# Averaging the next pair's group mean behind the second round's normalisation of the bases

## The diff under test

On VectorE the group mean is used behind the normalisation of the second round, and the affine step behind the making of the next bases. On TensorE the averaging is issued behind the last quarter of the second convolution.

```diff
 # VectorE, slot()
                 if lp:
                     pg_lo(p, 1)
+                if em:
+                    normalise(t, 1)
                 if gn:
                     group_x(g)
-                if em:
-                    normalise(t, 1)
+                if cv:
+                    stats_x1(0, 1, 1)
+                if lp:
+                    pg_lo(p, 2)
+                if em:
+                    next_bases(t, 1)
                 if gn:
                     affine_x(g)
-                if cv:
-                    stats_x1(0, 1, 1)
-                if lp:
-                    pg_lo(p, 2)
-                if em:
-                    next_bases(t, 1)
                 if cv:
                     add_x(a, 0, 3, t - 1)
 # TensorE, slot()
                 if em:
                     square_norms(t, 1)
+                if cv:
+                    conv2(a, 3, None)
                 if gn:
                     average_x(g)
-                if cv:
-                    conv2(a, 3, None)
```

More of the change, by code:

```diff
@@ L1107, in slot @@
                     pg_lo(p, 1)
-                if gn:
-                    group_x(g)
                 if em:
@@ L1112, in slot @@
                 if gn:
-                    affine_x(g)
+                    group_x(g)
                 if cv:
@@ L1119, in slot @@
                     next_bases(t, 1)
+                if gn:
+                    affine_x(g)
                 if cv:
```

## The computation

```python
def _gn(v, G=32, eps=1e-05):
    g = v.reshape(B_, G, C_ // G, H_, W_)
    m = jnp.mean(g, axis=(2, 3, 4), keepdims=True)
    s = jnp.var(g, axis=(2, 3, 4), keepdims=True)
    return ((g - m) / jnp.sqrt(s + eps)).reshape(v.shape)

# first block, on _gn(x)
x = einsum('oc,bchw->bohw', conv1_w, x) + conv1_b
m = mu
for _ in range(3):
    z = softmax(x_t @ m, axis=2)
    z_ = z / (EPS + z.sum(axis=1))
    m = _l2norm(xf @ z_, axis=1)
rec = relu(m @ z.transpose(0, 2, 1))
x = x0 + bn(einsum('oc,bchw->bohw', conv2_w, rec))

# second block, on v = _gn(x)
g_x, theta_x, phi_x = conv1x1(g), conv1x1(theta), conv1x1(phi)
y = (theta_x @ phi_x / N) @ g_x
x = x + bn(conv1x1_w(y)) + v
```

## Where the time went without the edit

| | before |
|---|---|
| median of 3 runs | 668.57 us (668.47 to 670.22) |
| profiled execution, its own time | 671.44 us |
| span of its profile | 669.5 us |
| TensorE matmul (PE) busy | 543.5 us, 81% |
| VectorE (DVE) busy | 518.8 us, 77% |
| ScalarE (ACT) busy | 372.9 us, 56% |
| GpSimd (POOL) busy | 158.3 us, 24% |
| mean granted clock of TensorE | 0.944 of full speed |

### Profiler output for the unedited kernel

One profiled execution on the slowest core, in us unless ns is written; L12 is line 12 of the kernel. 1 busy time (PEld: TensorE's weight loads), 2 busy tenths in 40 slices (PEclk: granted clock), 3 DMA queues, 4 the chain that ended last, 5 costly groups with the idle time before them and its releaser, 6 DMA issues. The chain is left out here.

```text
span 669.5 us, 17825 instructions
## 1 busy us (share of the span) xinstructions
PE 543.5 (81%) x7434; PEld 369.2 (55%) x7434; DVE 518.8 (77%) x1393; ACT 372.9 (56%) x564; POOL 158.3 (24%) x99
## 2 busy tenths in 40 slices
PE   0254657588999899989998899889997998899886
PEld 0143545355576566656765666666665675444543
DVE  5657759867889887988799888889898888867532
ACT  4414626563686567854885388637774524455242
POOL 0600400151205220430235021602061200221120
PEclk9996658788999899998999999999999899999889
DMA  6660190174018700790049204940293004201012
GB/s 261 89 227 1 26 275 18 64 128 188 2 32 185 259 2 3 199 295 13 2 159 242 106 2 142 192 174 2 59 204 119 2 6 154 95 32 64 32 63 95
DMA packets 80240, 70.53 MB, mean 105 GB/s; under 512 B 67616, under 2 KB 67616, under 8 KB 80032
## 3 DMA queue, kind: packets, MB, share of 16 engines
q1 hardware_dynamic: 80160, 69.39, 37.0%
HBM read 35.83 MB, written 16.78 MB: 79 GB/s over the span
## 5 line engine op out<-in xcount | busy, mean ns | idle before, releaser
L410 POOL TENSOR_TENSOR x_l<-x,x_h 128x1024 f16<-128x1024 f32 x32 | 68.9, 2154 | 86.1 <-ACT x_h L537 84.8
L428 POOL TENSOR_TENSOR x_l<-xs,x_h 128x1024 f16<-128x1024 f32 (+1 forms) x32 | 69.0, 2171 | 77.3 <-ACT x_h L524 77.3
L529 ACT ACTIVATE x<-x,gshift,gscale 128x1024 f32<-128x1024 f32 x32 | 39.5, 1234 | 57.4 <-DVE gshift L863 57.4
L999 DVE SCALAR_TENSOR_TENSOR pg_l<-ps,pg_h 128x512 f16<-128x512 f32 x64 | 43.7, 683 | 34.2 <-ACT pg_h L477 34.1
L477 ACT ACTIVATE pg_h<-ps 128x512 f16<-128x512 f32 x64 | 37.7, 595 | 52.6 <-PE ps L1234 52.6
L1228 PE MATMUL ps<-wpg_h,x_h 128*128 128x256 f16 x256 | 63.0, 284 | 0.0
L1228 PE MATMUL ps<-wpg_l,x_h 128*128 128x256 f16 x256 | 62.3, 282 | 0.0
L1228 PE MATMUL ps<-x_h,a_h 128*128 128x512 f16 x128 | 49.1, 384 | 6.0 <-DVE a_h L1022 5.9
L404 POOL TENSOR_TENSOR rstd<-gv,minus_half 128x2 f32<-128x2 f32 x16 | 11.2, 698 | 170.8 <-DVE gv L827 170.8
L1228 PE MATMUL ps<-mp_h,x_h 128*128 128x32 f16 x768 | 42.0, 178 | 10.2 <-ACT x_h L524 8.9
L1228 PE MATMUL ps<-rec_h,w2t_h 128*128 128x512 f16 x128 | 49.1, 384 | 0.9 <-DVE x L991 0.6
(11 more groups left out here) (229 smaller groups left out, 1506.2 us busy)
## 6 DMA issues: line engine op xcount, KB each, us to landing
image<-x_dram SPq DMA_DIRECT2D x16, 1024.0 KB, 7.4
xres<-x_dram SPq DMA_DIRECT2D x16, 1024.0 KB, 6.7
out_dram<-pack SPq DMA_DIRECT2D x16, 512.0 KB, 6.2
out_dram<-ob SPq DMA_DIRECT2D x16, 512.0 KB, 4.3
pack<-pack_dram SPq DMA_DIRECT2D x1, 1280.0 KB, 12.0
pack<-pack_dram SPq DMA_DIRECT2D x1, 939.0 KB, 5.3
xt_h<-x_h SPq DMA_TRANSPOSE x16, 5.1
xt_l<-x_l SPq DMA_TRANSPOSE x16, 5.1
```

Of the source, the lines that this page charges most:

```text
L410: nc.gpsimd.tensor_tensor(x1l[:, i, ct, :], x1[:, i, ct, :], x1h[:, i, ct, :], ALU.subtract).then_inc(pool_gn2.sem, 1)
L428: nc.gpsimd.tensor_tensor(xl[:, k, 0:n], xs[:, k, 0:n], xh[:, k, 0:n], ALU.subtract).then_inc(pool_gn1.sem, 1)
L529: nc.scalar.activation(x1[:, i, ct, :], x1[:, i, ct, :], ACT.Identity, bias=gshift2[:, ct:ct + 1], scale=gscale2[:, ct:ct + 1]).then_inc(a ...
L999: nc.vector.scalar_tensor_tensor(pl[:, 2 * j:2 * j + 2, :].rearrange("p t c -> p (t c)"), ps[:, 4 + j % 2, :], S_PHI / (S_XN * S_W), ph[:, ...
```

## A guess before measuring

VectorE and ScalarE, in fixed orders and waiting on each other, were taken to bound full slots, both feeding TensorE (81% busy). 5 x 1.9 = 9.5 us, a fifth absorbed, gave +7.5, hence 676.0 us, range 670.0 to 680.5.

## Timing with the edit

The kernel now needs 2.9% more time.

| | before | after |
|---|---|---|
| median | 669.08 us (668.33 to 670.22, 6 runs) | 690.95 us (684.58 to 692.93, 6 runs) |
| ratio, 95% interval | | 1.0291 (1.0261 to 1.0320), slower |
| profiled execution, its own time | 671.44 us | 692.93 us |
| span of its profile | 669.5 us | 691.1 us |
| PE, DVE, ACT busy | 543.5, 518.8, 372.9 us | 552.1, 523.5, 371.8 us |

The ratio puts the change at 0.0291 x 669.08 = 19.5 us slower. The two runs of after at 684.6 and 684.9 us had a mean granted clock of 0.955 on TensorE, the other four, at 690.9 to 692.9 us, 0.931 to 0.945. The mean over a whole execution hides where the clock falls: it is 0.944 in the profile before and 0.943 in the one after, as the first pair's slot, from its first normalisation to the next pair's, ran at 0.67 before (57.73 us) and at 0.88 after (57.88 us), with no gain in time.

What follows compares the result with a forecast made beforehand.

Steps and rivals of the forecast that it cites:

- the wait for the mean only becomes a wait for the root: VectorE, second round: with the mean behind the normalisation, its 1.40 us wait is replaced by one for the inverse root.
- 0.17 was the bound: VectorE, second round: normalisation can start at most 0.17 us earlier, since the inverse root ends only at 334.43.
- the next bases come about 0.35 us late: VectorE: the mean's 0.67 us enters before the scaled bases, the affine pair's 0.3 leaves; bases move from 338.40 to 338.75.
- the shift, pg_h and pg_l slip by about 2.6, 1.96 and 1.9 us: ScalarE's next-image normalisation waits for the shift until 339.95; pg_h slips to 341.15, VectorE's pg_l to 341.8.
- of 5 x 1.9 = 9.5 us about a fifth is absorbed, so +7.5 us: Five full slots each lose 1.9 us at pg_l; a fifth is absorbed later in the slot, leaving +7.5 us.
- The prediction counted TensorE as held: TensorE: the product of phi and g needs the late pg_l, so TensorE is held too; no separate size given.
- the prediction's sum before its discount: Five slots times the 1.9 us slip of pg_l, 9.5 us, before letting about a fifth be absorbed.
- The way not to be slower that the prediction named: Later waits swallow the slip; only earlier normalisation counts, 7 x 0.17 = 1.2 us, 667.4 us; within 0.3% 0.09, faster 0.06.

## Review

### Why the prediction was wrong in size

The change made the kernel 19.5 us slower (ratio 1.0291, 1.0261 to 1.0320). The main cause is the late scale and shift of the next pair's normalisation. Made on VectorE behind the next bases, they let ScalarE start that normalisation 2.64 us later. In ScalarE's fixed order the last part of pg_h (the high float16 half of the second block's phi and g) is queued behind it, and the third round of the bases starts about 1.8 us late in each of the five full slots, those in which all stages of the pipeline are on but at most one. That delay is 8.8 of the 21.3 us by which the five slots grew between the two profiles; the rest is for the most part TensorE's clock, which falls behind the idle time that the delay makes.

**That the wait for the mean only becomes a wait for the root** held. VectorE waited 1.40 us for the mean before and 1.93 us for the inverse root after; the normalisation gained 0.14 us on the root, where 0.17 was the bound.

**That the next bases come about 0.35 us late** held: 0.25 us.

**That the shift, pg_h and pg_l slip by about 2.6, 1.96 and 1.9 us** held: 2.64, 1.91 and 1.81 us. With the scale and shift alone moved, and nothing else, the kernel took 682.5 us against 666.1. With pg_h put ahead of the waiting activation, the changed kernel took 678.0 us (ratio 1.0175 instead of 1.0291), though the shift came as late: the larger part of the cost was the queue behind the wait.

**That of 5 x 1.9 = 9.5 us about a fifth is absorbed, so +7.5 us** is the step that failed. Nothing was absorbed, and the premise given for the discount, that VectorE has little idle time later in a slot, spoke against it. Above all, the delay set off more. Cut at the same VectorE instructions, the five full slots of the two profiles differ by 8.8 us up to the third round's logits (the direct delay), by 7.8 us from there to the third round's mass, by 3.1 us in the stretch behind that, and by 1.6 us at the slot's end. In the 7.8 us the granted clock fell in all five slots, to 0.69 once and 0.81 four times, where it was 1.00 in all five before. The prediction counted TensorE as held, but not that its rate changes when it is held: in one slot followed closely its idle time ahead of one average grew from 0.24 to 1.41 us, and the matmuls that followed ran at 1.2 instead of 2.4 GHz, 0.43 us apart instead of 0.22. The 3.1 us are for the most part a small VectorE instruction that then ran under a GpSimd subtraction and ended with it; with the scale and shift alone moved, its stretch was longer only in the four slots whose clock had fallen there. At the slot's end the clock falls before the change too, in three of five slots, and after it in four, so little of the loss lies there.

That the clock is a cause and no by-product is shown by adding matmuls that nobody reads in three idle gaps of the changed kernel: 677.4 us (ratio 1.0162, 1.0138 to 1.0187), though it does more work. In all five full slots the stretch with the 7.8 us was back at clock 1.00 and at 7.41 us, the stretch behind it at 5.12 us, and only the direct 1.8 us a slot remained, with one fall of the clock at the end of a slot. That is 10.8 us above before, near the 5 x 1.8 = 9 us of the direct delay and near the 9.5 us of the prediction's sum before its discount. The same kind of filling in the kernel before changed nothing (ratio 0.9988, 0.9960 to 1.0017). With pg_h put ahead of the waiting activation and the gaps filled as well, the changed kernel was 2.5 us above before (ratio 1.0038, 1.0012 to 1.0064), where 0.62 us of direct delay a slot, 5 x 0.62 = 3.1 us, were left.

The way not to be slower that the prediction named, that later waits swallow the slip, did not happen: at full clock the stretches behind the slip are as long as before within 0.01 us.

On the GpSimd part the Trainium skill ("Advanced Engine Details and Errata", "VectorE Performance Modes") says that VectorE's second SBUF port is shared with GpSimd, and that GpSimd's instructions and VectorE's two-port ones block each other. The trace agrees in that the instruction, 0.20 us alone, took 1.23 us and ended 0.05 us behind GpSimd's; whether it ran as a two-port one, no run here shows.

Two points stay open. In the last third of the slot TensorE idles 1.18 and 0.65 us and then 0.71 and 0.69 us, before and after the change alike, and the clock falls behind either pair of gaps in some slots and not in others, in both kernels; what decides it was not found, and the fillings were not tried apart. And with TensorE's average alone moved, VectorE's order as before, the kernel took 676.6 us against 666.1: the mean then holds the normalisation, which accounts for 6.4 us (0.75 us in each of five slots and 2.6 us in an earlier one). Its trace has some 3.2 us of half clock at the ends of full slots; as no trace of before was taken beside it, how much of the last 4 us that is stays open.

### What to carry to other kernels

Before a result is made later, read what stands behind its consumer in the consumer's queue: a wait in a fixed order delays everything behind it, here a pg_h that had nothing to do with the shift. Price a delay that makes TensorE idle at more than its length: read in the trace whether the matmuls behind the new gap keep their spacing, and if they do not, put the lost rate into the sum. Filling a gap with matmuls that nobody reads, with the same filling in the kernel before as control, separates the wait from the clock in two runs. And cut all slots of the pipeline, not one: one slot followed closely puts 0.97 us on its last stretch, which over five slots lost 1.6 us in all.

### What the runs showed of the hardware

In one full slot of the changed kernel the matmuls behind idle times of 1.41 and 1.06 us ran at half rate; in the kernel before, behind 0.24 and the same 1.06 us, they kept the full rate. Over the five full slots of each trace, the clock fell there in none of the kernel before (0.24 and 1.06 us), in two with pg_h put ahead of the waiting activation (0.87 to 0.88 and 1.06 us), in four with the scale and shift alone moved (1.40 and 1.06 us), in five with the whole change (1.40 to 1.41 and 1.06 to 1.07 us), and in none with the first gap filled. In these traces the longer gap goes with more falls, but it does not fix them: with the scale and shift alone moved, one slot ran at clock 1.00 in 71.37 us and the next, with the same instructions, at 0.95 in 74.52 us.

A VectorE instruction of 128 x 64 elements between SBUF tensors took 0.20 us with GpSimd idle, and 0.51 and 1.23 us under a GpSimd subtraction, ending 0.05 us behind it each time.
